# Adding a first-pass tile two groups after its matmuls, and branching on the fault flag before the last blocks' normalisation

**Profile.** The page is one execution under the profiler, slowest core; times in us unless marked ns, Lnnn a source line. Parts: engine busy times, 40 slices in busy tenths (PEclk is TensorE's granted clock), DMA queues, the critical chain, the costliest instruction groups (busy, mean ns, idle before and its releaser), DMA issues.

```text
span 2399.1 us, 55983 instructions
## 1 busy us (share of the span) xinstructions
PE 1550.1 (65%) x11844; PEld 852.9 (36%) x11845; DVE 1639.8 (68%) x7349; ACT 966.4 (40%) x3124; POOL 1562.0 (65%) x1599
## 2 busy tenths in 40 slices
PE   1265665666666666756666666666756656676999
PEld 1133333333333333323333333333333333333765
DVE  7697776776876866866875875865866675695400
ACT  4264444444543543543543543533543443351100
POOL 3777777777777777777777777776677576550000
PEclk7686656666656757766776776776777776788899
DMA  5332323233324233233343343243244243358294
GB/s 170 84 76 65 67 64 74 59 68 72 67 60 96 60 72 85 67 84 81 68 88 77 76 93 89 59 105 84 55 96 94 53 89 82 77 104 211 73 339 166
DMA packets 431600, 218.63 MB, mean 91 GB/s; under 512 B 321103, under 2 KB 379895, under 8 KB 430811
## 3 DMA queue, kind: packets, MB, share of 16 engines
q1 hardware_dynamic: 231927, 121.53, 18.0%
q0 software_dynamic: 50512, 52.28, 11.5%
q10 hardware_dynamic: 148644, 38.96, 7.9%
HBM read 167.08 MB, written 46.30 MB: 89 GB/s over the span
## 4 chain that ended last, share of the span: by engine, by line
PE 33%; DVE 24%; POOL 17%; issue 16%; DVEq 4%; DMA 4%; ACT 1%; SPq 0%; POOLq 0%; ACTq 0%
POOL rows L618 16%; PE ps L1527 11%; DVE arena_win L1180 9%; PE ps L1591 8%; DVE arena_win L1168 7%; PE ps L1689 6%; PE ps L1544 5%; DMA rows<-table,idx 3%; DVE wts L1076 2%; PE ps L1698 1%; DVE key_rel L1093 1%; PE ps L1553 1%; DVE hot L1260 1%; PE ps L1565 1%; DVE acc L1234 1%
## 5 line engine op out<-in xcount | busy, mean ns | idle before, releaser
L618 POOL DMA_INDIRECT rows<-table,idx x1568 | 1544.9, 985 | 582.5 <-issue 442.5
L1527 PE MATMUL ps<-arena_win 128*128 128x392 bf16 x2352 | 738.7, 443 | 471.6 <-DVE arena_win L1180 445.7
L806 ACT ACTIVATE edge_rows_f<-ps 128x392 fp8e4<-128x392 f32 x784 | 388.8, 496 | 1174.1 <-PE ps L1527 1152.2
L1180 DVE TENSOR_SCALAR arena_win<-iota_q,key_rel 128x392 bf16<-128x392 f16 x2352 | 773.7, 329 | 0.0
L1168 DVE TENSOR_SCALAR arena_win<-iota_l,keys 128x128 bf16<-128x128 f16 x2352 | 625.1, 266 | 116.9 <-PE ps L1527 111.8
L1527 PEld LDWEIGHTS ps<-arena_win 128*128 128x128 bf16 x2352 | 210.9, 116 | 759.4 <-DVE arena_win L1180 433.7
L1544 PE MATMUL ps<-wts,rows 128*64 128x48 f32 x6272 | 357.4, 274 | 182.2 <-DMA rows<-table,idx 151.9
L809 ACT ACTIVATE arena_win<-ps,neg_exact 128x392 bf16<-128x392 f32 x784 | 456.4, 582 | 0.0
L1544 PEld LDWEIGHTS ps<-wts,rows 128*64 128x64 f32 x6272 | 303.2, 184 | 376.4 <-issue 249.9
L1205 DVE TENSOR_TENSOR arena_coef<-arena_coef,ps 97x512 f32<-97x512 f32 (+1 forms) x145 | 99.7, 688 | 334.1 <-PE ps L1591 333.7
L1591 PE MATMUL ps<-node_rows_a,arena_rows 128*97 128x512 fp8e4 x590 | 217.3, 507 | 8.2 <-DVE arena_coef L1205 6.1
(11 more groups left out here) (175 smaller groups left out, 908.2 us busy)
## 6 DMA issues: line engine op xcount, KB each, us to landing
a_dram<-edge_rows_f SPq DMA_DIRECT2D x101, 392.0 KB
node_rows_a<-a_dram ACTq DMA_DIRECT2D x124, 256.0 KB, 3.0
types<-types_dram SPq DMA_DIRECT2D x204, 128.0 KB
rows<-table,idx POOLq DMA_INDIRECT x1568
keys<-keys_dram SPq DMA_DIRECT2D x784, 3.0 KB
arena_cols<-a_dram SPq DMA_DIRECT2D x4, 3136.0 KB, 11.2
acc<-a_dram SPq DMA_DIRECT2D x4, 3136.0 KB, 14.6
arena_coef<-a_dram SPq DMA_DIRECT2D x4, 3136.0 KB, 10.3
```

What stands on the lines that cost most here:

```text
L618: pool.indirect_dma_start(rows[:, u, t, :], None, tables[k], bass.IndirectOffsetOnAxis(ap=idx[:, u, t:t + 1].bitcast(u32), axis=0),).then_ ...
L806: act.activation(a_half[:, s // HW, :, (s % HW) * WD:(s % HW + 1) * WD], win.rearrange("p (b d) -> p b d", d=WD), ACT.Copy, saturate=True)
L1180: ins = dve.tensor_scalar(col_hot[:, j, v, :], iota_q[:, :], key_rel[:, u % 2, j, v:v + 1], None, ALU.is_equal)
L1527: ins = pe.matmul(ps[:, 3 + j, 0:WCOL], row_hot[:, j, v, :], col_hot[:, j, v, :], start=v == 0, stop=v == WVIS - 1)
```

**Old kernel.**

| what | value |
|---|---|
| median of 3 runs | 2401.65 us |
| lowest, highest | 2400.88, 2406.39 us |
| profiled execution, its own time | 2400.88 us |
| profiled span | 2399.1 us |
| PE busy | 1550.1 us (65%) |
| DVE busy | 1639.8 us (68%) |
| POOL busy | 1562.0 us (65%) |
| ACT busy | 966.4 us (40%) |

**Task.**

```python
# N = 6250 nodes, E = 200000 edges sorted by dst, 32 edge types, D = 64
h = relu(layernorm(x))
coeff = w_comp[etype]                                   # (E, 4)
msg = sum_b (h[src] @ weight[b]) * coeff[:, b]
x = x + relu(segment_sum(msg * edge_weight[:, None], dst, N) + bias)
h = relu(layernorm(x))
def sage(h, W_l, b_l, W_r):
    mean = segment_sum(h[src], dst, N) / max(count(dst), 1)
    return mean @ W_l + b_l + h @ W_r
x = x + sage(relu(sage(h, W1_l, b1, W1_r)), W2_l, b2, W2_r)
```

**Change tried.** In the periods' loop the call that adds a multiplied tile to its sums moves by one group, to the second group after that of the matmuls. In the last step matmuls and adds begin one group earlier, so 12 tiles instead of 10 are multiplied there, and the adds stand after the weights. Behind the loop, the flag is computed and branched on after three more tiles; the last blocks' normalisation, the rest of the tiles and the remainder product stand in the branch. The last 12 tiles get a place of their own (in `acc`) instead of the ring of six, and are loaded ahead of ring tiles 21 and 22. The second dense matrix, which is loaded over that place, waits for the last tile's matmuls. The copy of the remainder goes from VectorE to ScalarE.

```diff
-    LOAD_AT, MULT_AT, ADD_AT = 1, 4, 5
+    LOAD_AT, MULT_AT, ADD_AT = 1, 4, 6
-    IN_LOOP = 2 * (U - 3)
+    IN_LOOP = 2 * (U - 2)
+    AHEAD = IN_LOOP + 3
+    LOADED_AHEAD = AHEAD + RING
...
+        last_tiles = [acc[:, 0, n * 512:(n + 1) * 512].bitcast(f8).rearrange("p (h n) -> p h n", h=CH)
+                      for n in range(FULLC)]
...
             with sp.If(fault < 1):
...
+                sp.wait_ge(blk_summed, STEPS + 2)
+                for q in range(PAIRS, TILES_LAST):
+                    load_tile(q)
+                for q in range(LOADED_AHEAD, PAIRS):
+                    load_tile(q)
                 for f in range(FULLC + 1):
                     if f == 1:
-                        sp.wait_ge(blk_summed, STEPS + 2)
+                        sp.wait_ge(tile_mm, tiles_before(PERIODS) + TILES_LAST + 1)
...
             with act.If(fault < 1):
+                for j in range(2):
+                    blk_transposed(fixed(STEPS + j), j)
+                act.wait_ge(rest_mm, 1)
+                act.activation(sums_a[:, FULLC * 512:NBLK * P], ps[0:H3W, NBUF, 0:RESTH * HDST],
+                               ACT.Copy).then_inc(rest_copied, 1)
...
-                        if k == 0 and isinstance(t, int):
-                            if u > 3:
-                                add_last(2 * (u - 4))
-                        elif k == 0:
-                            if 0 <= r * U + u - ADD_AT < PAIRS - 2:
-                                add_tile_of(t, r * U + u - ADD_AT)
                         extra = dve.snap(regs[U + u], min_val=0, max_val=XMAX - 1)
+                        if k == 0 and not isinstance(t, int) and 0 <= r * U + u - ADD_AT < PAIRS - 2:
+                            add_tile_of(t, r * U + u - ADD_AT)
...
                             weigh(wts[:, u % 2, :, :, :], hot[:, u % 2, :, :], cf).then_inc(wts_ready, 1)
-                            if isinstance(t, int) and u > 3:
-                                add_last(2 * (u - 4) + 1)
+                            if isinstance(t, int) and u > 2:
+                                add_last(2 * (u - 3))
                             window_hots(it, u, 1)
+                            if isinstance(t, int) and u > 2:
+                                add_last(2 * (u - 3) + 1)
...
+            def last_blocks():
+                last = [(fixed(STEPS + j), j, slice(NBLK - 2 + j, NBLK - 1 + j)) for j in range(2)]
+                for at in last:
+                    blk_norm(*at)
+                for q in range(AHEAD, AHEAD + 3):
+                    add_last(q)
+                for n in range(6):
                     for at in last:
-                        blk_norm(*at)
...
+                        blk_split(n, *at)
+                for q in range(AHEAD + 3, PAIRS):
+                    add_last(q)
+                dve.wait_ge(parts_ready, STEPS + 3)
+                for q in range(PAIRS, TILES_LAST):
+                    add_last(q)
...
                         if k == 0:
                             window(it, u, 0)
-                            if isinstance(t, int) and u > 2:
-                                multiply_last(2 * (u - 3))
+                            if isinstance(t, int) and u > 1:
+                                multiply_last(2 * (u - 2))
```

More of the change, by code:

```diff
@@ L357, in gnn_kernel @@
         tile_loaded = [sem(f"tile_loaded{n}") for n in range(RING)]
+        last_loaded = [sem(f"last_loaded{n}") for n in range(FULLC)]
         tile_mm = sem("tile_mm")
@@ L539, in _, with load_tile @@
             step(fixed(STEPS - 1))
[L541 to L545, removed]
-                c, first, blocks = tile_source(PERIODS, q)
-                sp.wait_ge(tile_mm, tiles_before(PERIODS) + q - RING + 2)
-                sp.dma_start(ring[q % RING].bitcast(bf16)[:, :, 0:blocks * HDST // 2],
+            def load_tile(q):
+                c, first, blocks = tile_source(PERIODS, q)
+                if q < PAIRS:
+                    sp.wait_ge(tile_mm, tiles_before(PERIODS) + q - RING + 2)
+                    into, loaded = ring[q % RING], tile_loaded[q % RING]
+                else:
+                    into, loaded = last_tiles[q - PAIRS], last_loaded[q - PAIRS]
+                sp.dma_start(into.bitcast(bf16)[:, :, 0:blocks * HDST // 2],
                              a_dram[c * CH + 1:(c + 1) * CH + 1, :,
                                     first * HDST // 2:(first + blocks) * HDST // 2].rearrange("h p n -> p h n")
-                             ).then_inc(tile_loaded[q % RING], 16)
+                             ).then_inc(loaded, 16)
+            sp.wait_ge(a_stored[1], 16 * (STEPS + 1))
+            for q in range(LOADED_IN_LOOP, IN_LOOP + RING):
+                load_tile(q)
+            sp.wait_ge(win_read, STEPS * WPS + 2)
+            store_half(HALVES, 1)
+            for q in range(IN_LOOP + RING, LOADED_AHEAD):
+                load_tile(q)
             def load_matrix(chunk, buf, halves=CH):
@@ L556, in load_matrix @@
                              ).then_inc(a_loaded[buf], 16)
[L558 to L561, removed]
             sp.wait_ge(fault_known, 1)
@@ L565, in _ @@
                 sp.wait_ge(idx_ready, GROUPS + U)
+                for h in range(2):
+                    sp.wait_ge(a_stored[h], 16 * (STEPS + 1 + h))
+                sp.wait_ge(coef_done, STEPS + 1)
+                sp.wait_ge(mm_done, GROUPS + U)
+                sp.wait_ge(blk_summed, STEPS + 2)
+                for q in range(PAIRS, TILES_LAST):
+                    load_tile(q)
+                for q in range(LOADED_AHEAD, PAIRS):
+                    load_tile(q)
                 for f in range(FULLC + 1):
                     if f == 1:
-                        sp.wait_ge(blk_summed, STEPS + 2)
+                        sp.wait_ge(tile_mm, tiles_before(PERIODS) + TILES_LAST + 1)
                     if f == 2:
@@ L575, in _ @@
             with sp.Else():
+                for q in range(AHEAD, LOADED_AHEAD):
+                    sp.wait_ge(tile_loaded[q % RING], ring_loads(q))
                 sp.dma_start(xb[:, 0:NBLK - 1, :], node_rows(x, 0, NBLK - 1)).then_inc(s_xb, 16)
@@ L825, in _ @@
                 blk_deviation(fixed(STEPS + j), j, slice(NBLK - 2 + j, NBLK - 1 + j))
-            for j in range(2):
-                blk_transposed(fixed(STEPS + j), j)
             act.wait_ge(fault_known, 1)
@@ L1334, in aggregate @@
                             blk_layer(n, *at)
-                    for q in range(IN_LOOP, IN_LOOP + 3):
-                        add_last(q)
                     dve.wait_ge(faults_mm, 1)
@@ L1340, in aggregate @@
                     dve.nop().then_inc(fault_known, 1)
-                    for at in last:
-                        blk_norm(*at)
[L1343 to L1354, removed]
+                    for q in range(IN_LOOP, AHEAD):
+                        add_last(q)
[6 more added lines that the diff above has]
+                for n in range(6):
+                    for at in last:
+                        blk_split(n, *at)
[3 more added lines that the diff above has]
+                for q in range(PAIRS, TILES_LAST):
+                    add_last(q)
             def banks(width, p=P):
@@ L1467, in dense @@
                 dve.memset(parts2[:, :, HID:HID + 1], 1.0).then_inc(parts2_ready, 1)
+                last_blocks()
                 link = chain(chunk_step)
@@ L1579, in multiply_tile @@
                     pe.sem_inc(pe_waited, 1)
-                pe.wait_ge(tile_loaded[q % RING], loaded)
+                tile = ring[q % RING] if q < PAIRS else last_tiles[q - PAIRS]
+                pe.wait_ge(tile_loaded[q % RING] if q < PAIRS else last_loaded[q - PAIRS], loaded)
                 pe.sem_inc(pe_waited, 1)
@@ L1591, in multiply_tile @@
                     ins = pe.matmul(ps[0:H3W, bank, 0:512], tile_parts[n],
-                                    ring[q % RING][:, :, n * HDST:(n + 1) * HDST],
+                                    tile[:, :, n * HDST:(n + 1) * HDST],
                                     start=n == (2 if not upper and j == 0 and q < PAIRS else 0),
@@ L1607, in multiply_last @@
                 two = q > IN_LOOP
-                multiply_tile(PERIODS, q, ring_loads(q), n if two else n + 1, 7 if q < IN_LOOP or q % 2 == 0 else 4)
+                multiply_tile(PERIODS, q, ring_loads(q) if q < PAIRS else 16, n if two else n + 1, 7 if q < IN_LOOP or q % 2 == 0 else 4)
             def aggregate(k):
@@ L1640, in step @@
                             if isinstance(t, int):
-                                if u > 2:
-                                    multiply_last(2 * (u - 3) + 1)
+                                if u > 1:
+                                    multiply_last(2 * (u - 2) + 1)
                             elif 0 <= r * U + u - MULT_AT < PAIRS - 2:
@@ L1736, in begin_outputs @@
                         dense(f, order, lo, lo + UNITS[e][1])
+                for j in range(2):
+                    blk_transpose(fixed(STEPS + j), j)
```

(14 more changed lines are left out.)

**Forecast.** GpSimd's gathers bound most of the loop, VectorE's waiting bound 1630 to 2100 us; the change would leave gathers as the limit. From 2401.65 us, 72 in the loop and 4 behind it gave 2326 us, 8 in 10 between 2306 and 2362.

**After the run.** The edit saved 2.9% of the run time.

| what | before | after |
|---|---|---|
| median, same chips | 2404.02 us (2400.88 to 2408.52, 4 runs) | 2334.81 us (2333.18 to 2335.17, 4 runs) |
| ratio, 95% interval | | 0.9709 (0.9691 to 0.9728) |
| profiled span | 2399.1 us | 2333.0 us |
| loop's end (the reduction of the fault counts starts) | 2166.19 us | 2095.58 us |
| from there to the end | 232.9 us | 237.4 us |

The loop became 70.6 us shorter and the part behind it 4.5 us longer, which makes the 66.1 us between the two profiled spans.

The account below looks back on a forecast made before the run.

Parts of the forecast that it names:

- the loop would fall back on GpSimd's gathers: From 1630 to 2100 us, without VectorE's wait, gathers would set the pace at 1.282 us each instead of 1.483.
- The loop's term: In the periods' loop, 72 us less: 64, 5 and some 3 us from three parts of it.
- 64 us where the pace had been lost: From 1630 to 2100 us, 317 gathers at 1.282 us would take 406 us instead of 470.
- 5 us in the stretch ahead of it: From 1030 to 1630 us, 464 gathers at 1.282 us would take 595 us instead of 600.
- 3 us in the last groups: At the loop's end, some 3 us less, since fewer groups are left over when the gathers end.
- The way to the other side: TensorE waits for adds, VectorE for late windows; branch's 5.37 us and late loads follow: about 2412 us; slower 0.05.
- the 4 us behind the loop: Behind the loop, last tiles no longer wait for the ring; counted as 4 us less after possible losses from later loads.
- a DMA row of 4.43 us: Behind the loop, a DMA wait of 4.43 us that would go once the last tiles no longer wait for the ring.
- later loads of ring tiles: Behind the loop, these and later loads of the second matrix may give some gain back; no separate size given.
- the jump on the fault flag is moved and not removed: Behind the loop, the 5.37 us of issue at the branch are moved forward, not removed.

**Why the prediction was right, and where a step of it was not.**

**The main cause.** VectorE added each tile one group after TensorE was given it, and stood 333.7 us in 130 waits for it; two groups after, it stood 28.1 us. With only this distance changed in the kernel before, the time was 0.970 of before (0.9682 to 0.9717), the same as with the full change (0.9709, 0.9691 to 0.9728); with all of the change but the distance it was 1.0043 (1.0027 to 1.006).

**Why 334 us of wait gave only 70 us.** The prediction said that the loop would fall back on GpSimd's gathers, at 1.282 us each. It did: from 1630 to 2030 us they came every 1.299 us, where it had been 1.483 from 1630 to 2100. From 230 to 1630 us gathers paced the kernel already (624 from 230 to 1030 us before and 622 after, 464 and 465 from there to 1630 us), so the 183.0 us of this wait that lay there cost no time. With a quarter of the gathers left out and all matmuls kept, the changed kernel needed 1937.35 us and the kernel before 2265.21 us, a single execution each: without the gathers' floor the same change is worth 328 us. That is more than the 294.5 us by which the wait differs between these two, and a part of it may be the clock, whose mean was 0.865 against 0.771. The Trainium skill's page "Perfetto Trace Analysis", section "What 'DMA-bound' means", names a core bound by the engine that issues its DMAs, with that engine's track full of them, and says that the profiled window is the making of descriptors, not the transfer. The trace agrees on the window: the last gather's instruction is 0.94 us long, and its rows landed 7.62 us after it began. The track is not quite full here, with 0.30 us between two gathers.

**The loop's term.** Forecast were 72 us, made of 64 us where the pace had been lost, 5 us in the stretch ahead of it and 3 us in the last groups. Measured were 70.6 us. The last gather, before and after:
```profile
2146.64 0.97 POOL L618 DMA_INDIRECT rows<-table,idx  x1 [0.30 <-issue]
...
2084.51 0.94 POOL L638 DMA_INDIRECT rows<-table,idx  x1 [0.30 <-issue]
```
It was issued 62.1 us sooner, and the time from it to the loop's end shrank by 8.5 us, from 19.6 to 11.1: before, VectorE still had the weights of four groups to make when the last gather was issued, and after, none. The forecast 5 us did not come, since the gathers' pace up to 1630 us was already what it is after the change; the forecast 3 us were 8.5. That the two misses nearly cancel, and leave the sum within 1.4 us, is luck.

**The way to the other side.** The fear was that TensorE, with one bank, would stand before its tiles for the add of the tile before, and VectorE then behind TensorE's windows. TensorE's wait for the adds grew from 6.1 us to only 10.8 us in the whole span. VectorE's wait behind the windows did grow, from 111.8 to 338.6 us, but through the gathers, for whose data TensorE waited 550.3 us instead of 151.9.

**The step that failed: the 4 us behind the loop.** The prediction took 4 us off, because a DMA row of 4.43 us in the chain of waits would go. Instead that part grew by 4.5 us. The row was misread. TensorE in the kernel before, at the tile that this transfer brought and at its first matmul behind the jump on the fault flag:
```profile
2199.76 0.82 PE L1591 MATMUL ps<-node_rows_a,arena_rows 128*97 128x512 fp8e4 x3 [0.39 <-DMA node_rows_a<-a_dram]
...
2207.80 0.61 PE L1698 MATMUL ps<-from_parts,arena_coef 97*128 97x33 f32 x2 [6.18 <-issue]
```
The 4.43 us, from 2195.04 us on, were how long the transfer took, most of it under TensorE's work on earlier tiles; TensorE's own idle time for it was 0.39 us, so there was next to nothing to gain. And the loads were put in another order: the last two ring tiles stood behind twelve others, which SyncE needed 14.25 us to issue, and TensorE waited 6.87 us for them. The prediction had named later loads of ring tiles as something that may give a part back, but gave them no size. Loading these two after five of the twelve took that wait away: 230.2 us behind the loop instead of 237.4, less than the 232.9 us of the kernel before, and a ratio to the kernel before of 0.9665 (0.965 to 0.968). That the jump on the fault flag is moved and not removed was right: TensorE stood 6.18 us there before (0.8 us of it under VectorE's last add) and 5.09 us after (for VectorE, which came out of the same jump 3.83 us late), now with tiles still to do.

So the total of 2334.81 us lies 9 us above the forecast 2326 and within its range. Between the two profiled executions 66.1 us were gained where 76 were forecast; 8.5 of the missing 9.9 us are the term behind the loop, which had the wrong sign.

**What to carry to other kernels.**

A wait is worth what lies between it and the next limit: work out what each other engine would need per group without it (here 5.13 us for gathers and 4.2 for VectorE; with three gathers a group, 3.85 us at that pace, the changed kernel ran at 4.16 from 1030 to 1630 us), and forecast the larger. When one engine adds what another multiplies, one iteration of distance is too little if the producer runs the tile last in its own iteration; moving the call by one was the whole gain. In a chain of waits a DMA row here was the transfer's length, from issue to landing; look in the timeline for how long the engine stood idle before you count it, and put the loads that are needed first at the head of the issuing queue, since here each cost over 1 us to issue.

**What the runs showed of the hardware.**

- The clock was higher in the kernel with three gathers. The granted clock stands at one of two levels, 1.2 and 2.4 GHz: four matmuls of a tile took 1.92 us at a granted clock of 0.50 (from 2097.73 us in the changed kernel) and 1.04 us at 1.00 (from 2088.08 us), and a longer stretch shows a mean. From 1030 to 1630 us it was 0.72 in the changed kernel and 0.90 in the same kernel with three gathers, where TensorE was busy 418 us of 600 instead of 384 and ran 4016 matmuls instead of 3173. Its window matmuls went from 436 to 372 ns on average over the span. That is in line with the Trainium skill's page "TensorE: Matmul & The Clock Gate", section "What's actually happening", by which a gate sets the clock by how busy the engine has lately been. TensorE's busy time alone does not order the means: in the kernel before it was 64% from 230 to 1030 us and from 1030 to 1630 us, at 0.66 and 0.74. No run here separates the share of the 397.5 us that the clock gave from that of the gathers.
- Twelve loads of 192 KB, in eight pieces for each partition, took SyncE 14.25 us to issue, 1.19 us each, and a median of 5.2 us to land.
- The jump on the flag has no busy row of its own and still held TensorE for 5.37 us in the kernel before, behind VectorE's last add. In the changed kernel VectorE stood 3.83 us there with no releaser, and TensorE 5.09 us, until VectorE had normalised the last blocks. Why the jump takes so long no run shows.
